# A fused ViT layer: the token product with stationary weights, a new order of transfers, and the first normalisation on ScalarE

**Profiler page.** How to read it: one execution, slowest core, us unless ns; L and a number is a source line. 1 busy time by engine, 2 the same in 40 slices (tenths; PEclk the granted TensorE clock), 3 DMA queues, 4 the chain that set the end, 5 groups by cost and what they waited for, 6 DMA issues and landing times.

```text
span 1894.3 us, 49096 instructions
## 1 busy us (share of the span) xinstructions
PE 1674.9 (88%) x16544; PEld 1515.6 (80%) x16544; DVE 1586.1 (84%) x3270; ACT 977.8 (52%) x1917; POOL 616.1 (33%) x647
## 2 busy tenths in 40 slices
PE   5668999999999999999999999999999999999774
PEld 5657888888888888888888888888888888888664
DVE  5667888889888988898899888988988888889853
ACT  0223556555545665555556655555665455555541
POOL 1223234333323442333234333322443333232210
PEclk9878999999999999999999999999999999999987
DMA  5223333232333323223333232233323223322201
GB/s 193 73 64 90 105 96 93 73 89 79 91 104 95 94 77 96 80 81 98 104 92 90 79 92 82 83 104 104 88 77 94 86 78 96 104 70 72 75 25 32
DMA packets 163663, 165.57 MB, mean 87 GB/s; under 512 B 30910, under 2 KB 158496, under 8 KB 158752
## 3 DMA queue, kind: packets, MB, share of 16 engines
q1 hardware_dynamic: 163616, 164.94, 29.7%
HBM read 59.31 MB, written 13.65 MB: 39 GB/s over the span
## 4 chain that ended last, share of the span: by engine, by line
DVE 25%; SPq 25%; PE 21%; DMA 16%; issue 9%; ACT 1%; DVEq 0%; POOL 0%; POOLq 0%; ACTq 0%
SPq L434 22%; DMA g<-shares 7%; PE dense L698 6%; DMA k_stack<-part 5%; DMA shares<-sums 4%; DVE qk L1061 4%; DVE turned L1057 3%; DVE part L1070 3%; DVE part L1076 2%; PE score L582 2%; DVE qk L1072 2%; PE far L582 2%; DVE part L1074 2%; SPq L412 2%; DVE qk L1056 2%
## 5 line engine op out<-in xcount | busy, mean ns | idle before, releaser
L1205 POOL TENSOR_SCALAR_AFFINE_SELECT e_far<-e_far 128x512 f32<-128x512 f32 x256 | 184.9, 722 | 623.0 <-ACT e_far L863 622.0
L495 PE MATMUL dense<-tok_hi,x_hi 128*98 128x256 f32 x768 | 223.4, 291 | 29.9 <-DVE h L1010 20.3
L1197 POOL TENSOR_TENSOR x_lo<-x_raw,x_hi 128x1176 fp32r<-128x1176 f32 x62 | 173.3, 2815 | 223.4 <-ACT x_hi L802 223.4
L1025 DVE TENSOR_REDUCE negmax<-score 98x2 f32<-98x392 f32 (+1 forms) x384 | 202.4, 554 | 30.8 <-PE score L582 29.8
L495 PE MATMUL dense<-tok_hi,x_lo 128*98 128x256 f32 x768 | 217.1, 283 | 0.0
L495 PE MATMUL dense<-tok_lo,x_hi 128*98 128x256 f32 x768 | 216.8, 282 | 0.0
L698 PE MATMUL dense<-g_hi,sign 128*128 128x392 f32 x512 | 215.9, 422 | 0.2
L1025 DVE TENSOR_REDUCE negmax<-far 98x2 f32<-98x392 f32 (+1 forms) x384 | 201.4, 558 | 10.5 <-PE far L582 6.8
L863 ACT ACTIVATE e_far<-far 128x392 f32<-128x392 f32 x352 | 166.3, 501 | 82.1 <-PE far L614 82.1
L1211 POOL TENSOR_SCALAR_AFFINE_SELECT e_near<-e_near 68x272 f32<-68x272 f32 x256 | 203.9, 796 | 0.0
L873 ACT ACTIVATE xn<-dense,b,alpha 128x392 f32<-128x392 f32 x64 | 43.3, 677 | 284.2 <-PE dense L698 284.2
(11 more groups left out here) (168 smaller groups left out, 5006.6 us busy)
## 6 DMA issues: line engine op xcount, KB each, us to landing
x_raw<-x_in SPq DMA_DIRECT2D x32, 1176.0 KB, 5.3
q_stack<-part SPq DMA_DIRECT2D x384, 98.0 KB
k_stack<-part SPq DMA_DIRECT2D x384, 98.0 KB
g<-o_sums SPq DMA_DIRECT2D x256, 49.0 KB, 2.2
g<-shares SPq DMA_DIRECT2D x128, 98.0 KB
y_out<-h SPq DMA_DIRECT2D x32, 392.0 KB
sums<-o_sums SPq DMA_DIRECT2D x128, 6.1 KB, 1.9
q_stack<-guard SPq DMA_DIRECT2D x96, 12.2 KB, 2.7
```

What stands on the lines that cost most here:

```text
L495: mm = pe.matmul(dense[t // 2][0:Q, (t % 2) * D:(t % 2 + 1) * D], a[:, k, t * Q:(t + 1) * Q], b[:, k, :], start=(i == 0), stop=(i == len(s ...
L1025: dve.tensor_reduce(negmax[:, heads, 2 * image + qt], max_banks[f % 4][0:Q, 0:count * keys].rearrange("q (h k) -> q h k", h=count), AX.X, ...
L1197: pool.tensor_tensor(x_lo[:, at, :], x_raw[:, at, :], seen(x_hi[:, at, :]), ALU.subtract).then_inc(x_lo_done.sem, 1)
L1205: pool.affine_select(out=tile, in_=tile, compare_op=ALU.is_ge, fill=0.0, base=0, pattern=[[0, 4], [1, P]], channel_multiplier=-1).then_inc ...
```

**Old kernel.**

- time, median of 3 runs: 1897.29 us (1889.53 to 1899.89)
- the profiled execution: time, span: 1896.68 us, 1894.3 us
- busy share of the span: PE, DVE, ACT, POOL: 88%, 84%, 52%, 33%
- mean granted clock of TensorE: 0.971
- chain that ended last: DVE, SP queue, PE, DMA, issue: 25%, 25%, 21%, 16%, 9%
- of it, issuing the transfers of the stacks (L434): 22%

**Reference program.**

```python
h = patches(x) @ W                                   # 196 x 768 by 768 x 256
h = h + attention(layernorm(h))                      # 16 heads of 16, low-rank q, k, v, rotary, causal
h = h + gelu(layernorm(h) @ binarize(w1).T + b1) @ binarize(w2).T + b2      # 256 -> 1024 -> 256
```

**Modification.** The token product is computed turned: the weights (128 columns of them) are the stationary side and all 392 tokens stream past, in 36 matmuls of 392 columns in place of 72 of 256. ScalarE copies the two results to `h_turned`, and eight transposes turn them back. The copies of h that were kept on chip (`h_next`, `h_now`) become one store to HBM and one load. SyncE issues the load of x behind the guard rows, and the stacks side by side: q as soon as q's parts are there, then k. The first normalisation and the plain half of the first bf16 parts move from VectorE to ScalarE, `divide` goes ahead of `finish`, and the work on k's second and third part is laid around the second normalisation. The transposes of the feed-forward layer use other banks.

```diff
     # SyncE
-            for i, made in enumerate((part0_done, part1_done, part2_done)):
-                value = known(sp, made.all(n))
-                for r, (of_q, of_k) in enumerate(COMBOS):
-                    for side, stack, of in ((0, q_stack, of_q), (1, k_stack, of_k)):
+            for side, stack in ((0, q_stack), (1, k_stack)):
+                for i, made in enumerate((part0_done, part1_done, part2_done)):
+                    value = known(sp, made.count(n, side + 1))
+                    plain = known(sp, plain_done.count(n, side + 1))
+                    for r in range(len(COMBOS)):
+                        if COMBOS[r][side] != i:
+                            continue
...
         def body(c, ...):
-            if prefetch:
-                load_x(c + 3, c + 2)
             if ffn:
                 spread_shares(c - 1)
             if attend:
                 load_guard(c)
+            if prefetch:
+                load_x(c + 3, c + 2)
+            if ffn:
+                load_h(c - 1)
+            if front:
+                store_h(c + 1)
             if late:
                 store(c - 2)
             if front:
                 load_stack(c + 1, c)
...
     # TensorE
         def tokens(n, piece):
-            for i in range(9 * half, 9 * half + 9):
+            for i in range(6 * third, 6 * third + 6):
                 k, a, b = steps[i]
-                mm = pe.matmul(dense[t // 2][0:Q, (t % 2) * D:(t % 2 + 1) * D], a[:, k, t * Q:(t + 1) * Q], b[:, k, :], ...)
+                mm = pe.matmul(dense[kd][:, 0:N], b[:, k, kd * P:(kd + 1) * P], a[:, k, :], ...)
+        def turn_tokens(n):
+            pe.wait_ge(h_turned_ready.sem, h_turned_ready.all(n))
+            for t in range(TILES):
+                for k in range(KD):
+                    at = (t % 2) * D + k * P
+                    mm = pe.transpose(dense[t // 2][0:Q, at:at + P], h_turned[:, k, t * Q:(t + 1) * Q], w["ident"][:, :])
+                if t % 2:
+                    mm.then_inc(tok_done.sem, 1)
...
             if tok:
-                for piece in range(3, 8):
+                for piece in range(3, 6):
                     tokens(m, piece)
             if front:
                 project_v(n, 0)
+            if tok:
+                turn_tokens(m)
             if ffn:
-                turn_ffn(b, front, tok)
+                turn_ffn(b, attend)
...
     # ScalarE
+        def keep_turned_h(n, k):
+            act.copy(h_turned[:, k, :], dense[k][:, 0:N]).then_inc(h_turned_ready.sem, 1)
-        def move_to_next(n):
-            act.copy(h_next[:, :, :], h_new[:, :, :]).then_inc(in_next.sem, 1)
-        def move_to_now(c):
-            act.copy(h_now[:, :, :], h_next[:, :, :]).then_inc(in_now.sem, 1)
+        def normalise_front(n):
+            for t in range(TILES):
+                ins = act.activation(xn0[:, t, :], h_new[:, t, :], ACT.Identity, bias=shift0[:, t:t + 1], scale=rstd[0][:, t:t + 1])
...
         def keep_qk(n, m):
+            if m % 2 == 0:
+                act.copy(part[0][:, m, :], qk_banks[m % 2][:, 0:N]).then_inc(plain_done.sem, 1)
             act.copy(qk[:, m, :], qk_banks[m % 2][:, 0:N]).then_inc(qk_ready.sem, 1)
...
     # VectorE
-            dve.tensor_copy(part[0][:, at, :], qk[:, at, :]).then_inc(part0_done.sem, 1)
+            dve.tensor_copy(part[0][:, 2 * side + 1, :], qk[:, 2 * side + 1, :]).then_inc(part0_done.sem, 1)
...
         def body(c, ...):
+            if ffn:
+                divide(b)
             if late:
                 finish(c - 2)
-            if ffn:
-                divide(b)
...
-                for side in range(2):
-                    rotate(n, side)
-                    split_qk(n, side)
+                rotate(n, 0); split_qk(n, 0); middle_part(n, 0); last_part(n, 0)
+                rotate(n, 1); split_qk(n, 1)
             if ffn:
                 residual(b)
-                moments_of(1, b, h1)
-                normalise(1, b, h1)
+                stats_of(1, h1, range(TILES)); moments_of(1, b)
+            if front:
+                middle_part(n, 1)
+            if ffn:
+                normalise(b)
+            if front:
+                last_part(n, 1)
```

More of the change, by code:

```diff
@@ L257, in run_chunks @@
     table_probe = sb("table_probe", [Q, 1])
-    h_new, h_next, h_now, h1 = (sb("h_new", [Q, TILES, D]), sb("h_next", [Q, TILES, D]),
-                                sb("h_now", [Q, TILES, D]), sb("h1", [Q, TILES, D]))
+    h_new, h_now, h1 = sb("h_new", [Q, TILES, D]), sb("h_now", [Q, TILES, D]), sb("h1", [Q, TILES, D])
+    h_kept = nc.dram_tensor("h_kept", (CHUNKS, Q, TILES, D), FP32).ap()
+    shift0 = sb("shift0", [Q, TILES])
+    h_turned = sb("h_turned", [P, KD, N])
     stats = [sb(f"stats{i}", [Q, TILES, 6]) for i in range(2)]
@@ L304, in run_chunks @@
     x_loaded, x_hi_done, x_lo_done = w["x_loaded"], w["x_hi_done"], w["x_lo_done"]
+    tok_mm_done, h_turned_ready = event("tok_mm_done", KD), event("h_turned_ready", KD)
     tok_done, h_ready = event("tok_done", 2), event("h_ready", 2)
-    in_next, in_now = event("in_next", 1), event("in_now", 1)
+    h_stored, h_loaded = event("h_stored", DMA), event("h_loaded", DMA)
+    shift_done = event("shift_done", 1)
     stats_done = [event(f"stats_done{i}", TILES) for i in range(2)]
@@ L423, in load_stack @@
                 sp.wait_ge(near_done.sem, value1)
-            for i, made in enumerate((part0_done, part1_done, part2_done)):
-                value = known(sp, made.all(n))
-                sp.wait_ge(const_done.sem, CONSTS)
-                sp.wait_ge(made.sem, value)
-                for r, (of_q, of_k) in enumerate(COMBOS):
-                    for side, stack, of in ((0, q_stack, of_q), (1, k_stack, of_k)):
-                        if of != i:
+            for side, stack in ((0, q_stack), (1, k_stack)):
+                for i, made in enumerate((part0_done, part1_done, part2_done)):
+                    value = known(sp, made.count(n, side + 1))
+                    plain = known(sp, plain_done.count(n, side + 1))
+                    sp.wait_ge(const_done.sem, CONSTS)
+                    sp.wait_ge(made.sem, value)
+                    sp.wait_ge(plain_done.sem, plain)
+                    for r in range(len(COMBOS)):
+                        if COMBOS[r][side] != i:
                             continue
@@ L434, in load_stack, with store_h, load_h @@
                             sp.dma_start(stack[rows, :, :], part[i][:, 2 * side + rotary, :]).then_inc(stack_loaded.sem, 16)
+        def store_h(m):
+            dst = h_kept[m] if isinstance(m, int) else h_kept[bass.ds(sp.snap(m), 1)].rearrange("a q t d -> (a q) t d")
+            value = known(sp, h_ready.all(m))
+            sp.wait_ge(const_done.sem, CONSTS)
+            sp.wait_ge(h_ready.sem, value)
+            sp.dma_start(dst, h_new[:, :, :]).then_inc(h_stored.sem, 16)
+        def load_h(b):
+            src = h_kept[b] if isinstance(b, int) else h_kept[bass.ds(sp.snap(b), 1)].rearrange("a q t d -> (a q) t d")
+            value = known(sp, h_stored.all(b))
+            added = known(sp, h1_ready.all(b - 1)) if there(b - 1) else 0
+            sp.wait_ge(const_done.sem, CONSTS)
+            sp.wait_ge(h_stored.sem, value)
+            if there(b - 1):
+                sp.wait_ge(h1_ready.sem, added)
+            sp.dma_start(h_now[:, :, :], src).then_inc(h_loaded.sem, 16)
         def store(b):
@@ L459, in _ @@
         load_stack(0, -1)
+        store_h(0)
         body(0, ffn=False, late=False)
@@ L475, in tokens @@
         def tokens(n, piece):
-            t, half = divmod(piece, 2)
+            kd, third = divmod(piece, 3)
             if piece == 0:
@@ L485, in tokens @@
                     pe.wait_ge(h_ready.sem, h_ready.count(n - 1, 1))
-            if piece == 4 and there(n - 1):
+            if piece == 3 and there(n - 1):
                 pe.wait_ge(h_ready.sem, h_ready.all(n - 1))
-            if piece == 4 and there(n - 3):
+            if piece == 3 and there(n - 3):
                 pe.wait_ge(h1_ready.sem, h1_ready.count(n - 3, 1))
             steps = [(k, a, b) for k in range(KF) for a, b in ((x_hi, w["tok_hi"]), (x_lo, w["tok_hi"]), (x_hi, w["tok_lo"]))]
-            for i in range(9 * half, 9 * half + 9):
+            for i in range(6 * third, 6 * third + 6):
@@ L494, in tokens @@
                 k, a, b = steps[i]
-                mm = pe.matmul(dense[t // 2][0:Q, (t % 2) * D:(t % 2 + 1) * D], a[:, k, t * Q:(t + 1) * Q], b[:, k, :],
+                mm = pe.matmul(dense[kd][:, 0:N], b[:, k, kd * P:(kd + 1) * P], a[:, k, :],
                                start=(i == 0), stop=(i == len(steps) - 1))
-            if piece % 4 == 3:
-                mm.then_inc(tok_done.sem, 1)
-        def turn_ffn(b, front, tok):
+            if third == 2:
+                mm.then_inc(tok_mm_done.sem, 1)
@@ L502, in turn_ffn @@
+        def turn_tokens(n):
[6 more added lines that the diff above has]
+                    mm.then_inc(tok_done.sem, 1)
```

(142 more changed lines are left out.)

5 lines of the change are left out of this document (2 added, 3 removed).

**After the run.** Faster: a run takes 3.3% less time than it did.

The kernel after takes 1830.55 us (median of 4 runs, 1827.53 to 1837.25), against 1895.3 us for the kernel before (median of 4 runs): a ratio of 0.9669, 95% interval 0.9647 to 0.9692. A round, taken as the mean distance between one issue of `shares<-sums` and the next over the whole span, went from 54.32 to 52.12 us; 31 such rounds are 68 us, all of the difference between the two spans (1894.3 and 1826.0 us).

A forecast was written before the change was run, and what follows sets the result against it. It took a round of about 55 us as bound nearly equally by the stacks' ring and TensorE; 1 us net, 1.65 us of waiting and the residual's loss make 2.8 us, over 31 rounds 87 us: 1810 us, range 1768 to 1866 us.

The forecast's parts named there:

- The transfers of the stacks could start earlier because q goes first: Ring through the stacks on SyncE: with q issued first, transfers start when the stacks come free, about 3.4 us earlier.
- x takes 1.2 MB out of the way of the shares, and VectorE starts q and k 1 to 2 us earlier: Loading x behind the guard clears the shares' way; with divide ahead of finish VectorE starts q and k 1 to 2 us earlier.
- the leg that was blamed: Last leg of the shares, which were sent just behind x at 929.20; it was said to take 5.35 us.
- The token product gives 1 us net: TensorE's token matmuls: 8.6 us a round to become 6.6 us, eight transposes giving back about 1 us.
- The feared round trip through ScalarE: Turned tokens through ScalarE and its longer queue delay TensorE, some 1 us a round, 1925 us; slower by over 0.5%: 0.06.
- TensorE loses its 1.65 us of waiting for the stacks: TensorE's waits for the stacks, 52.7 us in all, were to go, saving 1.65 us a round.
- what it loses to the late residual: TensorE's loss to VectorE's late residual was also to go; no size of its own was given.
- the sum of 2.8 us: Expected shortening of each round: token product, waiting for the stacks and loss to the late residual together.

**Why the prediction was right in its direction and its range, and wrong about the stacks.**

The forecast was 1810 us, 2.8 us less in each round; measured were 1830.55 us and 2.20 us. The main cause of the gain is two things of nearly equal worth. First, the load of x no longer goes out just ahead of the shares, and `divide` goes ahead of `finish`. With these two edits and nothing else of the change, the kernel took 1859.26 us, 33 us less than the kernel before measured beside it (1892.21 us); the move of x alone gave 24 us, and `divide` ahead of `finish` was not tried alone. Second, the turned token product: put back to the old form in the kernel after, it costs about 28 us (1858.42 us against 1830.0 us for the kernel after with the old order of the stacks, on the same chip, and 1830.55 us for the kernel after itself in its own runs). The two add up to the whole: in the profiled executions a round goes from 54.32 to 53.16 us by the first and to 52.12 us by the second.

*The transfers of the stacks could start earlier because q goes first.* In the kernel before they did, but that was worth next to nothing, and this step failed. With q first as the only change of the kernel before, the issue started 0.2 us behind the last turned scores in place of 2.7 us, and TensorE's wait for the stacks was gone in the steady rounds; yet the ratio of the times was 0.9978. TensorE's wait for VectorE's residual (the addition of h, which frees a bank that the token product needs) grew from 20.3 to 35.3 us, and the round stayed at 54.32 us: what set it was the end of VectorE's work, not the order of the issue. In the kernel after, k's first part is ready when the stacks come free, in either order: with the old order put back it took 1830.0 us, the same.

*x takes 1.2 MB out of the way of the shares, and VectorE starts q and k 1 to 2 us earlier.* The shares go from VectorE to HBM by a store and back by a load. The mechanism and the size were right; the leg that was blamed was not. The last leg, the load of the shares, took 5.35 us before and 5.04 us without x ahead; the store of 25 KB in front of it went from 3.6 to 1.5 us in the median round. Counted from the reciprocal that starts the shares, and averaged over 26 rounds of the kernel before and of the one with both edits, `divide` began 2.5 us earlier (11.55 to 9.05 us), VectorE's first operation on q 1.3 us earlier (14.15 to 12.85 us, as `finish` now stands between), and the residual, which TensorE waited for, 1.5 us earlier (30.06 to 28.54 us).

*The token product gives 1 us net.* Right: 1.04 us a round by the run with the old form. The feared round trip through ScalarE cost TensorE 1.2 us in all.

*TensorE loses its 1.65 us of waiting for the stacks, and what it loses to the late residual.* The first was mis-sized. 52.7 us over all rounds gives 1.65 us each, but 21.3 us of it were two waits at the program's start, and the wait of a later round was 1.08 us. It is 0.76 us after, so the term gave 0.3 us a round. The waits at the start and one of a later round show it, first in the kernel before (922.18), then in the kernel after (993.25):

```profile
105.05 0.54 PE L578 MATMUL score<-mask_bf,ident_bf 98*98 98x392 bf16 x1 [15.66 <-DMA k_stack<-part]
157.22 0.56 PE L578 MATMUL score<-mask_bf,ident_bf 98*98 98x392 bf16 x1 [5.67 <-DMA k_stack<-part]
922.18 0.36 PE L578 MATMUL score<-mask_bf,ident_bf 98*98 98x392 bf16 x1 [1.15 <-DMA k_stack<-part]
```

```profile
154.95 0.56 PE L612 MATMUL score<-mask_bf,ident_bf 98*98 98x392 bf16 x1 [9.02 <-DMA k_stack<-part]
993.25 0.36 PE L612 MATMUL score<-mask_bf,ident_bf 98*98 98x392 bf16 x1 [0.56 <-DMA k_stack<-part]
```

Some of the wait is left because TensorE's own work behind the last turned score shrank too (from 20.5 to 18.4 us to its last up-projection), and it reaches the scores while the transfers, whose issue takes 16.2 us as against 15.8 us, still land. The second half was right, and worth more than the 0.15 us that the sum of 2.8 us leaves for it: 20.3 us in the kernel before, 0.65 us a round, and 0.2 us in all after. Stacks, residual and token product, 0.3 + 0.65 + 1.04, are 2.0 of the 2.20 us that were measured; they are not independent of one another, and the rest is not accounted for. That the forecast missed by only 20 us is in part luck: it put the stacks 1.3 us too high and the residual 0.5 us too low.

*What is left.* In the kernel after, three lengths end within a microsecond of one another: the stacks, TensorE's matmuls, and VectorE's splits of the gelu results ahead of the row maxima. With the old order of the stacks the scores started some 0.3 us sooner and took some 0.2 us longer, since VectorE was still busy. The store and load of h, the first normalisation on ScalarE and the lighter casts show no worth of their own in these runs: all of the change but the token product gives the same round as x and divide alone, 53.16 us. They were not tried one by one, the token product was not tried alone in the kernel before, and whether it needs the room they make is open.

**What to carry to other kernels.**

Look at what stands just ahead of a small transfer on a queue: a large prefetch that nobody waits for can hold up a few kilobytes that a whole engine waits for. Moving its issue cost nothing here and gave 24 us. A chain that shows a long run of issues is not yet a reason to reorder them; ask what the first of them waited for, and whether another wait of the bottleneck engine takes its place. Where a round has several rings of nearly one length, opening one of them can give nothing, and the worth of an edit depends on which others are made: with `divide` ahead of `finish`, and x put back ahead of the shares, the kernel took 1982.39 us, 4.7% more than the kernel before. Take the waits at a program's start out of a total before it is divided by the rounds.

**What the runs showed of the hardware.**

A small transfer behind a large one on the same queue landed only when the large one had landed. x, 1.2 MB, lands 5.2 us after its issue, and the store of the shares, 25 KB, some 0.2 us behind it, whether it was issued 0.6 or 1.8 us after x (medians):

| | x issued ahead of the store, us | store landed after, us | behind the landing of x, us |
|---|---|---|---|
| kernel before | 1.84 | 3.6 | 0.18 |
| q first in the kernel before | 1.29 | 4.1 | 0.17 |
| x ahead of the shares in the kernel after | 0.58 | 4.8 | 0.19 |
| x behind the guard rows | x long landed | 1.5 | |

The Trainium skill, on the page "DMA: Bandwidth & Descriptors", section "Two DMAs through the same engine are not ordered", says that descriptors in one queue of an engine start in order. The traces agree as far as landings tell: in these kernels no store that followed x landed less than 0.16 us behind it.

VectorE's two-input operations on 128 x 392 values take 0.55 us alone and about 1.0 us, up to 2.3 us, when a mask of GpSimd (`affine_select`) runs over a fifth or more of their time. In the kernel before that struck 149 of the 192 rotary operations, with x behind the guard rows and `divide` ahead of `finish` 66, and in the kernel after 66 as well. The time was not saved but moved: with those two edits, which leave these operations as they are, the rotary operations took 57 us less in all and the splits of q and k behind them 51 us more, so that from the first operation on q to the last split VectorE needed 15.8 us in place of 16.0 us. The groups of the product with the sines and of the first subtraction of a split show it (line, engine, operation, tiles, shapes, count, busy us, mean ns, idle before), first in the kernel before, then with those two edits:

```profile
L1057 DVE TENSOR_TENSOR turned<-turned,sin 128x392 f32<-128x392 f32 x64 | 64.0, 1000 | 0.0
L1072 DVE TENSOR_TENSOR qk<-qk,part 128x784 f32<-128x784 f32 x64 | 82.0, 1281 | 2.2
```

```profile
L1057 DVE TENSOR_TENSOR turned<-turned,sin 128x392 f32<-128x392 f32 x64 | 37.0, 578 | 0.0
L1072 DVE TENSOR_TENSOR qk<-qk,part 128x784 f32<-128x784 f32 x64 | 104.6, 1634 | 2.2
```

The Trainium skill, on the page "SBUF — State Buffer", section "SBUF: two separate sides", says that VectorE, in operations with two SBUF inputs, and GpSimd, where its operation reads SBUF, take a shared pair of ports by an exclusive lock; the lengthening here fits that, and no run here takes the masks away to show it alone.

When TensorE waited some 4 us in each round, with x issued ahead of the shares in the kernel after, the granted clock fell to 0.50 (1.2 GHz) for 3.4 or 6.8 us at a time, and token matmuls started 0.33 us apart in place of 0.18. So a wait of 4 us made the round 6 us longer.
